# Alternating first-layer and second-layer matmuls in the single tiles of a mixture-of-experts stage

**Trace summary.** One profiled execution on the slowest core, in us unless ns is written; L12 is line 12 of the kernel. 1 busy time (PEld: TensorE's weight loads), 2 busy tenths in 40 slices (PEclk: granted clock), 3 DMA queues, 4 the chain that ended last, 5 costly groups with the idle time before them and its releaser, 6 DMA issues.

```text
span 715.1 us, 19902 instructions
## 1 busy us (share of the span) xinstructions
PE 690.4 (97%) x6436; PEld 599.0 (84%) x6437; DVE 372.8 (52%) x728; ACT 397.2 (56%) x823; POOL 211.6 (30%) x313
## 2 busy tenths in 40 slices
PE   7999999989987899999999999999999999999997
PEld 6777777779876788888888888888888888888886
DVE  6788887668999543323332332333233222237666
ACT  4777767577764464554554454455455445555442
POOL 3000000010000535445444444554545344121110
PEclk9999999999999999999999999999999999999999
DMA  8467765484455533223222222322332223248765
GB/s 270 149 228 234 251 216 202 167 269 133 153 180 176 160 86 77 77 66 81 73 70 80 77 74 73 81 73 66 81 80 68 61 54 76 79 126 300 223 203 175
DMA packets 75303, 95.96 MB, mean 134 GB/s; under 512 B 43936, under 2 KB 52256, under 8 KB 75136
## 3 DMA queue, kind: packets, MB, share of 16 engines
q1 hardware_dynamic: 62784, 55.57, 26.0%
q0 software_dynamic: 12480, 39.86, 17.7%
HBM read 57.91 MB, written 28.18 MB: 120 GB/s over the span
## 4 chain that ended last, share of the span: by engine, by line
PE 80%; DVE 10%; DMA 4%; ACT 3%; issue 2%; SPq 0%; POOL 0%; DVEq 0%; POOLq 0%; ACTq 0%
PE bank L1441 33%; PE bank L1406 31%; DMA weight_stage<-in_wts 3%; PE bank L1417 3%; PE bank L1294 2%; DVE expert_weights L774 2%; PE bank L1335 2%; PE bank L1312 2%; PE bank L1286 2%; ACT expert_weights L557 1%; PE bank L1274 1%; PE bank L1324 1%; PE bank L1280 1%; PE bank L1356 1%; PE bank L1266 1%
## 5 line engine op out<-in xcount | busy, mean ns | idle before, releaser
L1441 PE MATMUL bank<-expert_weights,hidden_parts 128*128 (+1 forms) x2472 | 278.9, 273 | 1.6 <-DVE hidden_parts L1065 1.5
L684 ACT ACTIVATE hidden<-bank,b_columns 128x256 f32<-128x256 f32 x384 | 160.4, 472 | 204.8 <-PE bank L1406 201.9
L1406 PE MATMUL bank<-tile_rows_T,expert_weights 128*128 128x256 f16 x2304 | 262.5, 274 | 5.9 <-DMA tile_rows_T<-tile_rows 3.1
L1441 PEld LDWEIGHTS bank<-expert_weights,hidden_parts 128*128 128x128 f16 x2472 | 240.6, 98 | 31.7 <-DVE hidden_parts L1065 1.8
L1406 PEld LDWEIGHTS bank<-tile_rows_T,expert_weights 128*128 (+1 forms) x2304 | 226.2, 98 | 34.0 <-issue 6.7
L1065 DVE SCALAR_TENSOR_TENSOR hidden_parts<-hidden,hidden_parts 128x512 f16<-128x512 f32 x192 | 127.4, 690 | 167.2 <-ACT hidden_parts L689 167.1
L689 ACT ACTIVATE hidden_parts<-hidden 128x512 f16<-128x512 f32 x192 | 115.8, 632 | 0.0
L495 POOL DMA_INDIRECT expert_out_scratch<-y_rows,scatter_rows x64 | 72.5, 1133 | 53.7 <-POOL scatter_rows L491 53.7
L479 POOL DMA_INDIRECT tile_rows<-rows_scratch,gather_rows x64 | 66.7, 1043 | 38.6 <-POOL gather_rows L474 27.0
L1087 DVE SCALAR_TENSOR_TENSOR y_rows<-bank,b_rows 128x512 f32<-128x512 f32 x32 | 22.1, 692 | 84.4 <-PE bank L1441 81.9
L557 ACT ACTIVATE expert_weights<-weight_stage 128x1024 f32 (+1 forms) x38 | 39.8, 1056 | 26.9 <-DMA weight_stage<-in_wts 17.1
(11 more groups left out here) (178 smaller groups left out, 513.7 us busy)
## 6 DMA issues: line engine op xcount, KB each, us to landing
weight_stage<-in_wts POOLq DMA_DIRECT2D x20, 512.0 KB, 5.1
weight_stage<-in_wts SPq DMA_DIRECT2D x16, 512.0 KB, 4.3
expert_weights<-in_x SPq DMA_DIRECT2D x15, 512.0 KB, 5.3
rows_scratch<-normed_parts SPq DMA_DIRECT2D x8, 512.0 KB, 2.9
rows_T_scratch<-normed_T SPq DMA_DIRECT2D x8, 512.0 KB, 6.3
base_scratch<-expert_weights SPq DMA_DIRECT2D x8, 512.0 KB, 4.5
tile_rows_T<-rows_T_scratch SPq DMA_DIRECT2D x16, 256.0 KB, 4.0
weight_stage<-base_scratch SPq DMA_DIRECT2D x16, 256.0 KB, 3.7
```

Of the source, the lines that this page charges most:

```text
L684: ins = A(hb[:, k, i * TILE:(i + 1) * TILE], bank[UP_B[k]][:, i * TILE:(i + 1) * TILE], ACT.Silu, bias=b1s[:, ds(eb + (2 * k + i), 1)], sc ...
L1406: ins = mm(bank[UP_B[k]][:, i * TILE:(i + 1) * TILE], Wt[:, ds(e4 + c, 1), a, col:col + P].rearrange("p a n -> p (a n)"), xt[:, q, 2 * m + ...
L1441: ins = mm(bank[Y_B[q]][:, h * C:(h + 1) * C], hs[:, q, a, i, h * P:(h + 1) * P], Wt[:, ds(e4 + (2 + i // 4), 1), m, i % 4 * C:(i % 4 + 1) ...
```

**Starting point.**

- time, median of 3 runs: 718.84 us (716.58 to 720.08)
- profiled execution: 716.79 us, span 715.1 us
- TensorE matmul busy: 690.4 us, 97%
- TensorE weight load busy: 599.0 us, 84%
- VectorE busy: 372.8 us, 52%
- ScalarE busy: 397.2 us, 56%
- granted TensorE clock, mean: 0.994 of full
- single tiles, first-layer matmuls: from 578.0 us to 621.8 us

**Task.**

```python
xn = _layernorm(x, axis=-1)
x = x + attn(xn) + ffn(xn)                    # x: (8, 512, 256), so 4096 rows of 256
# ffn, with C = 256, I = 1024, E = 8 experts, two chosen per row
gates = softmax(relu(xf @ Wr1 + br1) @ Wr2 + br2)
tg, ti = top_k(gates, 2); tg = softmax(tg / 2)
out = silu(xf @ Ws1 + bs1) @ Ws2 + bs2        # shared expert, all rows
for e in range(E):
    h = silu(xf @ We1[e] + be1[e]) @ We2[e] + be2[e]
    out = out + sum(tg * (ti == e)) * h
```

**Change tried.** A new function does the first layer of tile j+1 and the second layer of tile j in one loop: after every two matmuls of the first layer comes one of the second. It replaces the pair of calls for six of the seven steps; the last, before which the closing tiles' first layer runs, is as it was. The second layer of tile j is waited for in two halves (`h_lo` at `J * 4 + 6` and `J * 4 + 8`), the first of them ahead of the first matmul of the loop.

```diff
+            def single_up_and_down(j):
+
+                J, q = j + N1, j % 2
+                up_e4, down_e4 = single_e4[j + 1 - NP], single_e4[j - NP]
+                pe.wait_ge(xt_in[1 - q], ((j + 1) // 2 + NP // 2 + 3) * 16)
+                pe.wait_ge(y_ev, J + 1)
+                for k in range(2):
+                    pe.wait_ge(h_d, J * 4 + (2 * k - 2))
+                    pe.wait_ge(h_lo, J * 4 + (2 * k + 6))
+                    for i in range(4):
+                        col = (4 * k + i) * P
+                        for n, (c, a, m) in enumerate(cam):
+                            up_ins = mm(bank[UP_B[2 * q + k]][:, i * P:(i + 1) * P],
+                                        Wt[:, ds(up_e4 + c, 1), a, col:col + P].rearrange("p a n -> p (a n)"),
+                                        xt[:, 1 - q, 2 * m + c, 0:P], start=(n == 0), stop=(n == 5))
+                            if n % 2 == 1:
+                                da, dm = THREE[n // 2]
+                                ins = mm(bank[Y_B[q]][:, 0:C], hs[:, q, da, 4 * k + i, 0:P],
+                                         Wt[:, ds(down_e4 + (2 + k), 1), dm, i * C:(i + 1) * C].rearrange("p a n -> p (a n)"),
+                                         start=(k == 0 and i == 0 and n == 1), stop=(k == 1 and i == 3 and n == 5))
+                    up_ins.then_inc(up_ps, 2)
+                ins.then_inc(y_ps, 1)
+
...
             for j in range(NP, NT):
                 if j + 1 < NT:
-                    single_up(j + 1)
+                    single_up_and_down(j)
                 else:
                     closing_up(N2, 1, 0, after_single=True)
-                down(j + N1, j % 2, single_e4[j - NP], row_halves=(0,))
+                    down(j + N1, j % 2, single_e4[j - NP], row_halves=(0,))
```

**Forecast.** The prediction took TensorE as the limit, busy 4.98 of every 5.00 us at full clock. From 718.8 us it added 13.3 us of stalls and took off 1.8 us for mixing: 730.3 us, predicted as 730, between 726 and 734.

**After the run.** Run time went up by 2.3%.

The changed kernel took 735.25 us in the median of 4 runs (733.07 to 737.01), the kernel before 719.46 us in the runs beside them: a ratio of 1.023, 95% interval 1.0203 to 1.0258. It is slower by about 16 us. The profiled execution took 736.08 us with a span of 734.4 us.

A forecast was written before the change was run, and what follows sets the result against it.

The forecast's parts named there:

- a stall of 13.3 us: Ahead of five of six mixed loops, TensorE waits about 2.6 us for half 0's low part, 2.7 with refilling; 13.3 us.
- a gain of 1.8 us: Over six mixed loops, cheaper matmuls could save 3.9 us; about a third to a half counted, 1.8 us.
- the clock behind a stall: In the mixed loops, TensorE was taken as the limit at full clock; no cost for a lower clock was counted.
- if mixing lets all go at 82 ns: In mixed loops, 256-column matmuls fall from 110 to 82 ns; a loop takes 5.9 in place of 6.56 us.

**Why the prediction was right or wrong.**

The forecast was 730 us (726 to 734), from a stall of 13.3 us less a gain of 1.8 us; measured were 735.25 us. Direction and main cause were right; the sum fell short by some 5 us, and outside the range, through a cost left out (3 us), a gain that isn't there (1.8 us counted, 0.3 us found) and stalls sized too small (by 1.2 us).

**The main cause, a stall of 2.9 us ahead of five of the six loops.** Mixing puts the last first-layer matmul of a tile at the end of its loop, and the next loop can't begin before ScalarE has done the silus of both halves and the high part of half 0, and VectorE its low part. Before the change, the 24 second-layer matmuls of the tile before covered that chain. The prediction put it at 2.7 us each and 13.3 us in all (five times 2.7 would be 13.5); the trace after shows 2.9 us each, 14.5 us of the 17.1 us that the six steps became longer. The proof is a run that kept the mixing and only let ScalarE write the high part of half 0 before the silus of half 1: the chain then runs under the loop before, TensorE waits 0.3 us in all, and the time is 718.56 us against 718.71 us of the kernel before. That order of ScalarE alone, unmixed, changes nothing (718.73 us). The early wait alone makes no stall either (720.44 us), as the second layer of the tile before still covers the chain.

**The step that failed by omission: the clock behind a stall.** The prediction priced the stall as idle time and kept TensorE at full clock behind it. In the trace after, the granted clock is 0.50 of full, the level of 1.2 GHz, for 3.4 us behind each of the five stalls. With 40 matmuls on the identity matrix put into each stall it stayed at 1.00 throughout, and a loop took 9.40 us in place of 10.04 us. So the clock cost 0.6 us a loop, 3 us of the 17.1 us by the traces. That is less than the 1.7 us that 3.4 us at half speed would suggest, since the matmuls of these loops don't run at the array's rate even at full clock, as the next point shows: while the array is slow the handing out gets ahead of it, and behind the first stall the 47 matmuls at full clock then went through in 3.31 us, 70 ns each.

**The step that failed in its mechanism: "if mixing lets all go at 82 ns".** The prediction took TensorE's array as the limit, as it was busy 4.98 of every 5.00 us, read 82 ns for a 128-column matmul as a price of the matmul, and counted 1.8 us of gain for spreading the wide ones between them. But the 82 ns are no property of the matmuls. With the place of the weights given as a constant (expert 0's for all single tiles), matmuls, shapes and waits unchanged, the 48 matmuls took 56 ns each, a tile 5.30 us in place of 6.56 us, and the kernel 710.77 us in place of 718.83 us. What limits a single tile is the handing out of instructions: 72 matmuls with their weight loads and 48 register instructions of 46 ns take TensorE's sequencer 6.56 us, 91 ns a matmul, in whatever order they stand. A mixed loop at full clock took 6.55 us behind filled stalls, the same. The mean hid it, because a part of the tile, the 256-column matmuls at 110 ns, is slower than 91 ns and lets the sequencer get ahead. The first 15 of the 128-column matmuls then go at 56 ns, and once that lead is used up the other 33 go at 93 ns, which makes 82 ns in the mean. Only the first mixed loop ran in 5.3 us, behind a pair's 48 wide matmuls, where it had a lead; the same step took 5.6 us before, for the same reason. That is the only gain that mixing had, 0.3 us.

The sum with the measured terms: 14.5 us of stalls, about 3 us of low clock, less 0.3 us, makes 17.2 us, against 17.1 us in the two traces and 15.8 us between the medians.

The Trainium skill, in "TensorE: Matmul & The Clock Gate", section "Back-to-back issue gap", gives about 81 ns a matmul for sustained pairs of weight load and 128-column matmul. The mean of 82 ns in the trace of before is close to it, but the run with constant addresses had such pairs at 56 ns, so here the measurement decides and 81 ns is not the floor of a pair.

**What to carry to other kernels.**

Interleaving the matmuls of two stages takes away the cover that one stage gave to the other's chain: before mixing, ask what runs between a tile's last first-layer matmul and the first use of its result, and whether the engines between them produce the first half early. Before reordering matmuls for a better rate, find out whether the array or the sequencer sets that rate; here the sign was a group at 82 ns a matmul, with no wait and with register instructions between, that fell to 56 ns without them, and order couldn't help it. Each stall of 2.9 us here also cost clock, so look at the granted clock behind a stall before pricing it.

**What the runs showed of the hardware that wasn't expected.**

- Computed weight addresses cost a single tile 1.26 us of 6.56 us, and the kernel 8 us of 719 us by the medians (4.5 to 9.6; 6.5 us in the traces), though TensorE shows as busy 97% throughout: overlapping matmul records hide gaps in the handing out. In the narrow stretches of before the matmul counts show it, as the 3.0 us of 48 matmuls (62 ns) behind a long second layer became 3.9 us (82 ns) behind a short one.
- 128-column matmuls, each with its own weight load, ran at 56 ns for 48 in a row. The Trainium skill, in "TensorE: Matmul & The Clock Gate", section "Wait — 56ns, not 53.3ns?", has 55.6 ns start to start for back-to-back matmuls of 128 columns at the warm clock, and the 56 ns of this trace, with a weight load ahead of each, agree.
- A wait that hardly stops the array can still cost. Put ahead of the first layer in the unmixed kernel, it took 0.4 to 0.5 us a tile: the matmuls behind it ran at 91 to 93 ns in place of 82 ns, and the kernel took 720.44 us in place of 718.71 us. That fits a sequencer that can't work ahead past a wait. In the changed kernel it didn't: in the stall from 593.8 to 596.6 us no register instruction of the loop behind was handed out. That the same lost lead is the cost of the wait in the unmixed kernel is argued from this and wasn't tested by itself.
- The granted clock fell to 0.50 only after a stall was over, 0.1 to 0.9 us into the dense work behind it, and stayed there for 3.4 us, in all five loops behind a stall of 2.9 us.
